# Session weights picked by POOL, second stage in pairs of steps, loads of x moved from ACT to SP

### What is the reference?

```python
# first: every channel is convolved causally with its own kernel K of length 1024
K = 2.0 * einsum('hn,hnl->hl', Ct, exp(dtA[:, :, None] * arange(1024))).real
y = irfft(rfft(x, n=2048) * rfft(K, n=2048)[None], n=2048)[..., :1024] + x * D[:, None]
x = x + y * (arange(1024)[None, :] < length[:, None])[:, None, :]
# second: every batch row has the weights of its session (8 sessions, 64 x 128 each)
W, b = W_sess[session_ids], b_sess[session_ids]
h = gelu(einsum('bct,bch->bht', x * cmask[:, :, None], W) + b[:, :, None])
out = einsum('bht,hs->bst', h, W2) + b2[None, :, None]
x = x + out * tmask[:, None, :]
```

### What does the change do?

The weights of all 8 sessions are loaded once, in two DMAs, to a tile ws. POOL picks from it each batch row's weights by a session number in a register and masks them in the same instruction, 64 picks in all. The loads of x that ACT issued in the first stage are issued by SP, between the load of windows and the stores of y. In the second stage TensorE does two hidden steps and then two output steps, one pair of hidden steps ahead; hid has four buffers in place of two and shares memory with the windows' tile wf.

```diff
@@ -126,10 +126,11 @@
         yst = sb("yst", [P, 2, 2, DUOS, P])
 
         xc = sb("xc", [P, PG, T])
-        hid = sb("hid", [P, 2, 2, HALF])
+        hid = wf[:, 4:8].rearrange("p k (b t) -> p k b t", b=2)
         tmask = sb("tmask", [P, 2, HALF], F16)
         z = sb("z", [P, ZRING, T])
         wb = sb("wb", [P, PAIRS, HID])
+        ws = sb("ws", [P, SESS, HID])
 
         row_i = xc[:, PG - 1, :].bitcast(I32)
 
@@ -191,7 +192,7 @@
         y_last = sem("y_last")
         y_stored = [sem(f"y_stored{n}") for n in range(2)]
         xc_loaded = [sem(f"xc_loaded{n}") for n in range(PG)]
-        wb_loaded = sem("wb_loaded")
+        in_ws = sem("in_ws")
         wb_masked = sem("wb_masked")
         row_done = sem("row_done")
         mm1_done = sem("mm1_done")
@@ -277,12 +278,12 @@
                 for h in range(2):
                     store_channel(i, k, h)
 
-            def load_weights(i, k):
-
-                for b in range(2):
-                    s = sp.value_load(sids[0:1, bass.ds(i * GROUP + (2 * k + b), 1)], min_val=0, max_val=SESS - 1)
-                    sp.dma_start(wb[b * C:(b + 1) * C, bass.ds(i * PG + k, 1), :].rearrange("c q n -> c (q n)"),
-                                 w_sess[bass.ds(s, 1)].rearrange("s c n -> (s c) n")).then_inc(wb_loaded, 16)
+            def load_x(i, k):
+                need(sp, x_added, i * GROUP + 2 * (k - PG + 1))
+                for h in range(2):
+                    for g in range(2):
+                        sp.dma_start(xin[g * B:(g + 1) * B, k % PG, h], chunk_rows(x, i * PG + k, h, g)
+                                     ).then_inc(x_loaded[k % PG], 16)
 
             def load_first_x(k):
                 for h in range(2):
@@ -312,21 +313,20 @@
             sp.dma_start(sids[:], sid.rearrange("(a b) -> a b", a=1)).then_inc(in_sids, 16)
             sp.dma_start(bs[:], b_sess).then_inc(in_late, 16)
             sp.dma_start(w2_s[:], w2).then_inc(in_late, 16)
+            for b in range(2):
+                sp.dma_start(ws[b * C:(b + 1) * C], w_sess.rearrange("s c n -> c s n")).then_inc(in_ws, 16)
             sp.dma_start(b2_col[:], bass.AP(b2.tensor, 0, [[0, 2], [1, C], [1, 1]])).then_inc(in_late, 16)
 
             def body1(i):
                 for k in range(PG):
                     if pair_exists(i, k + 2):
                         load_w(i, k + 2)
+                    if pair_exists(i, k + 2) and not (isinstance(i, int) and i == 0 and k == 0):
+                        load_x(i, k + 2)
                     if not (isinstance(i, int) and (i == 0 and k == 0 or i == BODIES - 1 and k == PG - 1)):
                         store_y(i - (k == 0), (k - 1) % PG)
                     if k % 2 == 1 and makes(i):
                         store_kernels(i * 2 + (k // 2 + AHEAD))
-                    if isinstance(i, int) and i == 0 and k == 0:
-                        sp.wait_ge(in_sids, 16)
-                    elif k == 0:
-                        sp.wait_ge(wb_loaded, i * (GROUP * 16))
-                    load_weights(i, k)
                     if isinstance(i, int) and i == BODIES - 1 and k == 1:
                         sp.wait_ge(tables_done, 1)
                         for n in range(2):
@@ -401,17 +401,21 @@
             pool.wait_ge(krow_done, 1)
             decay_arguments(nc.gpsimd, slice(GROUP, 2 * GROUP), mag_arg[1])
 
-            def mask_weights(i):
-                own = bass.ds(i * PG, PG)
-                pool.wait_ge(wb_loaded, i * (GROUP * 16) + GROUP * 16)
-                nc.gpsimd.tensor_tensor(wb[:, own, :], wb[:, own, :],
-                                        cols[:, own, 2:3].to_broadcast([P, PG, HID]), ALU.mult
-                                        ).then_inc(wb_masked, 1)
+            def pick_weights(i, k):
+                pair = bass.ds(i * PG + k, 1)
+                for b in range(2):
+                    own = slice(b * C, (b + 1) * C)
+                    own_sid = pool.value_load(sids[0:1, bass.ds(i * GROUP + (2 * k + b), 1)], min_val=0, max_val=SESS - 1)
+                    nc.gpsimd.tensor_tensor(wb[own, pair, :], ws[own, bass.ds(own_sid, 1), :],
+                                            cols[own, pair, 2:3].to_broadcast([C, 1, HID]), ALU.mult
+                                            ).then_inc(wb_masked, 1)
+                    pool.wait_ge(wb_masked, i * GROUP + (2 * k + b + 1))
 
             def body1(i):
                 if not (isinstance(i, int) and i == 0):
                     pool.wait_ge(tables_done, 1)
-                    mask_weights(i - 1)
+                    pool.wait_ge(in_sids, 16)
+                    pool.wait_ge(in_ws, 32)
                 for k in range(GROUP):
                     if isinstance(i, int) and i == BODIES - 1 and k == GROUP - 1:
                         break
@@ -421,9 +425,15 @@
                                             ).then_inc(x_added, 1)
                     if k == 0 and decays_left(i):
                         decay_arguments(nc.gpsimd, bass.ds(i * GROUP + 2 * GROUP, GROUP), mag_arg[1])
+                    if k % 2 == 1 and not (isinstance(i, int) and i == 0):
+                        pool.wait_ge(x_added, i * GROUP + (k + 1))
+                        if isinstance(i, int) and i == BODIES - 1:
+                            for n in range(3 * (k // 2), min(3 * (k // 2) + 3, 2 * PG)):
+                                pick_weights(i - 1 + n // PG, n % PG)
+                        else:
+                            pick_weights(i - 1, k // 2)
 
             bodies_of(pool, body1)
-            mask_weights(BODIES - 1)
 
 
             for k in range(STEPS - 1):
@@ -435,13 +445,6 @@
 
         @block.scalar
         def _(act):
-            def load_x(i, k):
-                need(act, x_added, i * GROUP + 2 * (k - PG + 1))
-                for h in range(2):
-                    for g in range(2):
-                        act.dma_start(xin[g * B:(g + 1) * B, k % PG, h], chunk_rows(x, i * PG + k, h, g)
-                                     ).then_inc(x_loaded[k % PG], 16)
-
             act.dma_start(ai[:], a_imag).then_inc(in_ai, 16)
             act.dma_start(ccs[:], cc).then_inc(in_ai, 16)
             act.wait_ge(in_la, 16)
@@ -490,8 +493,6 @@
 
             def body1(i):
                 for k in range(PG):
-                    if pair_exists(i, k + 2) and not (isinstance(i, int) and i == 0 and k == 0):
-                        load_x(i, k + 2)
                     if pair_exists(i, k + 1):
                         split_x(i, k + 1)
                         split_w(i, 2 * (k + 1))
@@ -521,9 +522,9 @@
 
             for k in range(STEPS):
                 act.wait_ge(mm1_done, k + 1)
-                need(act, mm2_done, k - 1)
+                need(act, mm2_done, k - 3)
                 for b in range(2):
-                    nc.scalar.activation(hid[:, k % 2, b, :], ps_h[:, k % 2, b, :], ACT.Gelu,
+                    nc.scalar.activation(hid[:, k % 4, b, :], ps_h[:, k % 2, b, :], ACT.Gelu,
                                          bias=cols[:, k // 2, b:b + 1]).then_inc(hid_done, 1)
 
 
@@ -848,13 +849,13 @@
 
 
             pe.wait_ge(y_done, C)
-            pe.wait_ge(wb_masked, BODIES - 1)
+            pe.wait_ge(wb_masked, (BODIES - 1) * GROUP)
 
             def hidden(k):
                 q, half = k // 2, slice((k % 2) * HALF, (k % 2 + 1) * HALF)
                 need(pe, hid_done, 2 * (k - 2) + 2)
                 if k % 2 == 0 and q == PAIRS - PG:
-                    pe.wait_ge(wb_masked, BODIES)
+                    pe.wait_ge(wb_masked, B)
                 if k == 0:
                     pe.wait_ge(early_rows, 32)
                     pe.wait_ge(late_rows, 32)
@@ -870,16 +871,18 @@
                 pe.wait_ge(hid_done, 2 * k + 2)
                 need(pe, z_done, k - 1)
                 for b in range(2):
-                    last = nc.tensor.matmul(ps_o[b * C:(b + 1) * C, k % 2, :], w2_s[:], hid[:, k % 2, b, :],
+                    last = nc.tensor.matmul(ps_o[b * C:(b + 1) * C, k % 2, :], w2_s[:], hid[:, k % 4, b, :],
                                             start=True, stop=True)
                 last.then_inc(mm2_done, 1)
 
             for k in range(2):
                 hidden(k)
-            for k in range(STEPS):
-                outputs(k)
-                if k + 2 < STEPS:
-                    hidden(k + 2)
+            for q in range(PAIRS):
+                if q + 1 < PAIRS:
+                    for k in range(2 * q + 2, 2 * q + 4):
+                        hidden(k)
+                for k in range(2 * q, 2 * q + 2):
+                    outputs(k)
 
 
 _INS = ["x", "itok_B_78_3631", "itok_B_0_7", "itok_B_2182_4065", "_lenS", "L0_cond_log_dt", "L0_cond_C",
```

### What did one profiled run look like?

How to read it: one execution, slowest core, us unless ns; L and a number is a source line. 1 busy time by engine, 2 the same in 40 slices (tenths; PEclk the granted TensorE clock), 3 DMA queues, 4 the chain that set the end, 5 groups by cost and what they waited for, 6 DMA issues and landing times.

```text
span 443.2 us, 7766 instructions
## 1 busy us (share of the span) xinstructions
PE 409.1 (92%) x2268; PEld 250.4 (57%) x2268; DVE 323.4 (73%) x541; ACT 242.5 (55%) x321; POOL 185.7 (42%) x160
## 2 busy tenths in 40 slices
PE   2199999999998999999999999988999999999995
PEld 1068788787776777867866887862222222222221
DVE  6859987787877967958959865451767777777775
ACT  4573853664654745636636544332665665665663
POOL 3203445225324334235224325240665665666654
PEclk9999999999999999999999999999999999999999
DMA  2389789999998899898988979965489889999883
GB/s 70 77 225 305 194 247 278 259 261 227 269 253 231 243 270 244 238 255 261 262 218 265 279 232 268 255 154 159 149 244 271 234 256 269 244 248 270 244 274 143
DMA packets 96380, 103.56 MB, mean 234 GB/s; under 512 B 10078, under 2 KB 79846, under 8 KB 96358
## 3 DMA queue, kind: packets, MB, share of 16 engines
q1 hardware_dynamic: 64214, 87.37, 69.5%
q10 hardware_dynamic: 32144, 15.92, 13.3%
HBM read 69.41 MB, written 33.85 MB: 233 GB/s over the span
## 4 chain that ended last, share of the span: by engine, by line
PE 31%; SPq 30%; DMA 21%; DVE 8%; issue 7%; ACT 2%; ACTq 0%; POOL 0%; DVEq 0%
SPq L213 19%; DMA kr<-krow 16%; PE ps_y L865 15%; PE ps_t L873 14%; SPq L284 4%; SPq L283 3%; DMA wf<-kr 3%; SPq L264 3%; DVE wl L684 1%; PE ps_y L813 1%; DVE yst L689 1%; DMA xc<-xcd 1%; DMA xcd<-yst 1%; ACT wh L485 1%; DMA ld<-in_L_cond_log_dt 1%
## 5 line engine op out<-in xcount | busy, mean ns | idle before, releaser
L420 POOL TENSOR_TENSOR yst<-yst,xin 128x512 f32<-128x512 f32 x63 | 82.3, 1323 | 154.1 <-DVE yst L689 154.1
L813 PE MATMUL ps_y<-wh,xh 128*128 128x384 f32 (+2 forms) x320 | 114.2, 357 | 4.7 <-DVE wl L684 4.0
L526 ACT ACTIVATE hid<-ps_y,cols 128x512 f32<-128x512 f32 x128 | 80.9, 685 | 65.0 <-PE ps_y L865 65.0
L432 POOL TENSOR_TENSOR z<-z,xc 128x512 f32<-128x512 f32 x63 | 80.0, 1270 | 61.3 <-DVE z L751 61.3
L684 DVE TENSOR_TENSOR wl<-wf,wh 128x896 fp32r<-128x896 f32 x64 | 70.4, 1103 | 46.5 <-ACT wh L485 46.4
L813 PE MATMUL ps_y<-wh,xl 128*128 128x384 f32 (+2 forms) x320 | 104.2, 326 | 0.0
L813 PE MATMUL ps_y<-wl,xh 128*128 128x384 f32 (+2 forms) x320 | 103.9, 325 | 0.0
L485 ACT CAST wh<-wf 128x896 fp32r<-128x896 f32 x64 | 58.5, 940 | 64.3 <-DMA wf<-kr 64.3
L813 PEld LDWEIGHTS ps_y<-wh,xh 128*128 128x128 f32 x320 | 60.1, 188 | 37.2 <-issue 28.9
L751 DVE SCALAR_TENSOR_TENSOR z<-ps_t,b_col,tmask 128x512 f32<-128x512 f32 x64 | 48.0, 750 | 42.8 <-PE ps_t L873 42.8
L865 PE MATMUL ps_y<-xc,wb 64*128 64x512 f32 x256 | 72.0, 640 | 1.5 <-DMA xc<-xcd 1.5
(11 more groups left out here) (123 smaller groups left out, 326.5 us busy)
## 6 DMA issues: line engine op xcount, KB each, us to landing
wf<-kr SPq DMA_DIRECT2D x31, 1024.0 KB, 7.1
xcd<-yst SPq DMA_DIRECT2D x127, 128.0 KB, 6.2
out<-z SPq DMA_DIRECT2D x31, 512.0 KB, 5.3
xc<-xcd SPq DMA_DIRECT2D x30, 512.0 KB, 4.4
xin<-in_x ACTq DMA_DIRECT2D x116, 128.0 KB, 6.4
wb<-in_L_cond_W_sess SPq DMA_DIRECT2D x64, 32.0 KB, 3.3
xin<-in_x SPq DMA_DIRECT2D x12, 128.0 KB, 3.2
wf<-kr SPq DMA_DIRECT2D x2, 512.0 KB, 4.9
```

The costliest lines, as they stand in the source:

```text
L420: nc.gpsimd.tensor_tensor(own, own, xin[:, k // 2, k % 2], ALU.add).then_inc(x_added, 1)
L432: nc.gpsimd.tensor_tensor(z[:, m % ZRING, half], z[:, m % ZRING, half], xc[:, m % PG, half], ALU.add).then_inc(out_done, 1)
L526: nc.scalar.activation(hid[:, k % 2, b, :], ps_h[:, k % 2, b, :], ACT.Gelu, bias=cols[:, k // 2, b:b + 1]).then_inc(hid_done, 1)
L813: last = nc.tensor.matmul(dst, v[:, xs, h, cols], lags(w, (2 * k + h) % 4, c, duos), start=(c == 0 and t == 0), stop=False)
```

### What were the times without the change?

| what | value |
|---|---|
| time, median of 3 runs | 443.94 us (442.81 to 447.25) |
| profiled execution: its own time / its span | 445.15 us / 443.2 us |
| busy over the span: PE, DVE, ACT, POOL | 92%, 73%, 55%, 42% |
| window 200 to 250 us (first stage): PE, DVE, ACT, POOL busy | 47.09, 40.28, 28.12, 18.50 us |
| the same window: DMA share, GB/s | 0.89, 253 |
| window 360 to 400 us (second stage): PE, DVE, ACT, POOL busy | 40.00, 29.14, 24.62, 24.84 us |
| the same window: DMA share, GB/s | 0.92, 249 |
| chain that ended last, over the span: PE, SP queue, DMA | 31%, 30%, 21% |
| granted TensorE clock, all slices | full |

### What was predicted before the run?

The prediction took the SP queue to bound the first stage, 64% of the time. From 443.9 us it added 42 for SP's longer rounds, took off 10 for shorter landings and issues and 8 for the second stage: 468 us (445 to 487).

### What happened to the run time?

The edit cost 0.55% of the run time.

| what | value |
|---|---|
| changed kernel, median of 20 runs | 447.09 us (445.66 to 449.52) |
| kernel before, median of 20 runs beside it | 444.80 us (442.79 to 447.25) |
| ratio of the times, 95% interval | 1.0055 (1.0037 to 1.0074) |
| span of the profiled execution, after (before) | 444.4 us (443.2) |
| busy over the span: PE, DVE, ACT, POOL | 90%, 71%, 53%, 48% |

A forecast was written before the change was run, and what follows sets the result against it.

The forecast's parts named there:

- SP as the bound of the first stage: First stage, 64% of the time: the SP queue bounds it, although TensorE is busy for 48 of 50 us.
- The four loads of x cost SP 3.1 us a pair: First stage: four x loads took 3.06 us back to back on ACT, so SP's round of two pairs gains 6.1 us.
- The fetch of weights under the landing costs nothing: First stage: one pair's weight picks, issued while kernel rows land (5.0 to 5.3 us), cost SP nothing; the other pair's 3.1 us.
- the landing and the issues should get shorter; I take off 10 us: First stage: a longer round leaves the DMA engines less crowded, shortening kernel-row landings and SP's issues, 10 us off in all.
- 42 less the 10: First stage: 3.0 us more a round over some 14 rounds, 42 us at most, less 10 us for shorter landings and issues.
- The way to the other side that the forecast named: SP's waits are slack, rounds stay 16.9 us; only second stage and 2 MB less weights show: 433 us; over 1% faster, 0.14.
- Second stage: Second stage: 64 fewer changes of matmul shape, about 0.15 us each, give 10 us; 8 us counted, DMA engines 92% busy.
- POOL's picks fit into its idle time: POOL: picking the weights there fits into its idle time; no time was added for it.
- The direction: Whole kernel: slower by over 1% had chance 0.80, within 1% 0.06, faster by over 1% 0.14.

### Why was the prediction wrong?

The forecast was 468 us (445 to 487), slower; measured were 447.09 us, slower by 0.55%.

- **The main cause of the outcome.** The change joins gains and losses of about one size. Moving the loads of x to SP costs 15 us: with them back on ACT the changed kernel took 431.7 us, 2.8% under the kernel before. Batches of weight picks (six, six and four) ahead of POOL's last additions cost 6 us: with the last picks put behind them the kernel took 440.9 us. The paired steps give 8 us: with single steps it took 455.0 us. The weights taken off SP give some 12 us: so much earlier did the first stage end than before where ACT issued the x loads in both kernels. Without that gain the move of the loads alone took the kernel before to 512.0 us.
- **SP as the bound of the first stage: right.** The forecast read it from a chain of waits that stayed on SP although TensorE was 94% busy or more. With the x loads off SP the round of two pairs fell from 17.23 to 16.13 us, TensorE's own work; with x loads and weights both on it, the round rose to 21.8 us with no wait in it.
- **The four loads of x cost SP 3.1 us a pair: right**, 3.07 to 3.12 us.
- **The fetch of weights under the landing costs nothing: right for the kernel before.** There SP still waited, after the fetch, in all eleven landings between 60 and 260 us, 11.8 us in all. It would not have held for shorter landings: with x loads and weights both on SP the rows landed in 2.1 to 3.1 us, and the stretch took up to 4.7 us of SP's own work.
- **The step that failed:** "the landing and the issues should get shorter; I take off 10 us". This term was far too small. The landing of the kernel rows fell from a mean of 5.3 us to 2.4 us, 2.9 us a round; the eight stores of y, 0.71 us each at the median before and 0.62 us after, give 0.7 us more. Over 14 rounds that is some 50 us, not 10. Per round of SP: 6.1 us of x come, 3.1 us of weights go, 2.9 us and 0.7 us go, and 0.4 us of waits for kernel rows not yet made come. That is about zero, and the first stage grew by 4 us in place of 32 (42 less the 10). The reason given for the term, that a longer round leaves the DMA engines less crowded, failed with it: the round of SP stayed at 17.3 us. With the weights off SP and the x loads on ACT the landing already took only 3.3 us (2.7 to 3.8) in a round of 16.1 us; with x loads and weights both on SP it took 2.5 us. So each of the two moves alone shortens the landing. Why it was 5 us only where ACT issued x loads and SP fetched weights, the runs don't tell.
- **The way to the other side that the forecast named** had the round unchanged, the landing taking up the new issues, and 433 us. Of its 2 MB less 1.6 MB came (103.56 to 101.99 MB in all). The round came out near that (17.23 us against 16.92), but not because SP's waits were slack: with the x loads taken off SP the time fell by 15 us. And it too had nothing for the stretch between the stages.
- **Second stage: right in size.** 8 us were forecast, as a limit that the busy DMA engines would set; single steps cost 7.9 us. But the DMA engines went from 249 to 278 GB/s at the same busy share of 0.92 (360 to 400 us), and nothing shows that they held the stage. The groups of four started 1.01 and 1.06 us apart in turn, where the forecast read 1.03 to 1.06, and a change of shape less saved 0.18 us where it put about 0.15. A pair of batch rows gained 0.35 us, 11 us over 31 pairs; some 1.8 us of them were lost again to the start at a lower clock, and the rest isn't accounted for. The Trainium skill says on its page TensorEngine Tiling (Array Packing), section Key Properties, that changing the tiling mode drains TensorE. The trace agrees: eight matmuls of one shape and eight of the other take 3.79 us, where four and four in turn take 2.07 us, so half as many changes save 0.35 us a pair.
- **"POOL's picks fit into its idle time": wrong in the last body.** They do so elsewhere, but there the picks of two or three pairs are done in a row, 1.13 us or more a pick. POOL's last addition came 5.6 us after its input was ready, and the stretch between the stages lengthened from 9.0 to 13.9 us. TensorE, idle for 6.4 us of it where it had been for 1.5 us, restarted at a granted clock of 0.50. The Trainium skill, page TensorE: Matmul & The Clock Gate, section What's actually happening, gives 1.2 GHz as the clock of an idle engine; the trace agrees, 0.50 of 2.4 GHz. With the idle time back at 1.6 us the clock stayed full.
- **The direction was luck in part.** "Slower" came out, but the 4 us of the first stage are less than the 8 us of the second, and the forecast had nothing for the stretch between the stages, which tipped it. With the last picks put behind the last addition, and all else as in the change, the kernel took 440.9 us, 0.6% less than the one before (ratio 0.9937, 0.9907 to 0.9968).

### What carries over to other kernels?

When a queue engine is on the chain, add up its issues and its own waits apart: a chain that names a DMA from its issue to its landing swallows whatever the engine issued in between. That work is hidden only while the landing is the longer of the two. And a landing is no constant: here it fell from 5.3 to 2.4 us when the engines around it issued other things, so a forecast should say what it costs if a landing halves. Before an engine's issues are moved, compare the other engine's idle time with that of the one that takes them: here ACT had room for the loads (55% busy), and SP waited only about 1 us in a round of 17. Work put on an idle engine is free on average and not at a hand-over; look at what stands right behind it in the last iteration.

### What was not expected of the hardware?

- Kernel rows of 16 KB landed 5.3 us after the issue of their store (4.7 to 6.5) where ACT issued the x loads and SP fetched weights, and 2.3 to 3.3 us after it, by the means, in the five other kernels, whether the x loads, the weights or both had moved. The traces show it without its cause.
- A store of y held SP for 0.71 us at the median in the kernel before, and for 0.60 to 0.63 us in the others, also where ACT still issued the x loads. The cause is open here, too.
- The DMA engines' busy share was no measure of what they could still do: 0.91 and 251 GB/s before, and 0.89 and 262 GB/s for the same stretch (60 to 160 us) with weights off SP and x loads on ACT. In the second stage they went from 249 to 278 GB/s (360 to 400 us) at a share of 0.92 in both.
- TensorE idle for 1.5 to 1.8 us between the stages kept its full clock in three kernels; idle for 6.3 to 7.9 us it started at 0.50 in three others. That made eight hidden matmuls take 3.67 in place of 1.99 us, and the second stage was 1.8 us shorter in the changed kernel once its clock stayed full.
